# Turned one-hots from a broadcast table in the attention layer of a graph network

**Profiler page.** The page is one execution under the profiler, slowest core; times in us unless marked ns, Lnnn a source line. Parts: engine busy times, 40 slices in busy tenths (PEclk is TensorE's granted clock), DMA queues, the critical chain, the costliest instruction groups (busy, mean ns, idle before and its releaser), DMA issues. The chain is left out here.

```text
span 4781.6 us, 75466 instructions
## 1 busy us (share of the span) xinstructions
PE 3657.9 (76%) x15107; PEld 2688.7 (56%) x15108; DVE 2583.7 (54%) x10017; ACT 852.8 (18%) x2506; POOL 3217.9 (67%) x3404
## 2 busy tenths in 40 slices
PE   2366666666566666666799998998987988998988
PEld 2244444444444444444577777777774666666666
DVE  8544444444334443444466666666665766766765
ACT  4100000000011111111122222222221222322232
POOL 3477777777677777777677666666626777766762
PEclk7677787778899998999677777777777999999999
DMA  5544444444444444444344444444424555555552
GB/s 159 138 130 131 129 131 127 129 132 129 123 135 137 138 138 137 137 137 139 98 126 125 108 106 108 109 109 105 109 57 127 151 159 149 152 147 142 156 145 81
DMA packets 331910, 612.91 MB, mean 128 GB/s; under 512 B 84587, under 2 KB 217766, under 8 KB 331302
## 3 DMA queue, kind: packets, MB, share of 16 engines
q0 software_dynamic: 159744, 440.25, 35.0%
q1 hardware_dynamic: 152505, 153.21, 10.4%
q10 hardware_dynamic: 19056, 12.87, 1.0%
HBM read 542.07 MB, written 63.99 MB: 127 GB/s over the span
## 5 line engine op out<-in xcount | busy, mean ns | idle before, releaser
L582 POOL DMA_INDIRECT g_G<-t,srcI x1664 | 1586.1, 953 | 507.2 <-issue 507.2
L755 PE MATMUL g_ps<-g_G,g_oh 128*128 128x256 f32 x3328 | 1032.3, 461 | 476.1 <-DMA g_G<-t,srcI 370.5
L755 PEld LDWEIGHTS g_ps<-g_G,g_oh 128*128 128x128 f32 x3328 | 727.7, 229 | 745.6 <-issue 391.4
L876 POOL DMA_INDIRECT g_G<-t,srcI x832 | 796.0, 957 | 404.8 <-issue 242.0
L1463 POOL DMA_INDIRECT g_G<-t,srcI x832 | 793.8, 954 | 301.3 <-issue 253.0
L1806 PE MATMUL g_psA<-g_win,g_ohT 128*128 128x257 f32 x1664 | 544.2, 412 | 121.1 <-issue 57.0
L1215 PE MATMUL g_ps<-g_Gp,g_oh 128*128 128x264 f32 x1664 | 535.5, 485 | 12.2 <-issue 9.5
L1565 DVE CUSTOM_DVE_ANT_0 g_junk<-g_G,g_psA 128x257 f32<-128x257 f32 x832 | 348.3, 419 | 311.1 <-PE g_psA L1806 286.1
L1816 PE MATMUL g_ps<-g_G,g_oh 128*128 128x257 f32 x1664 | 506.3, 388 | 0.0
L636 DVE TENSOR_SCALAR g_oh<-iota,g_relx,g_wx 128x128 f32<-128x128 f32 x1664 | 451.4, 362 | 70.7 <-PE g_ps L755 46.4
L1215 PEld LDWEIGHTS g_ps<-g_Gp,g_oh 128*128 128x128 f32 x1664 | 393.2, 245 | 105.0 <-issue 13.1
(11 more groups left out here) (293 smaller groups left out, 4089.8 us busy)
## 6 DMA issues: line engine op xcount, KB each, us to landing
g_G<-t,srcI POOLq DMA_INDIRECT x3328
g_relb<-relrow SPq DMA_DIRECT2D x52, 512.0 KB, 5.7
g_own<-t SPq DMA_DIRECT2D x159, 128.0 KB, 2.3
t<-g_t SPq DMA_DIRECT2D x53, 132.0 KB
g_rec<-t SPq DMA_DIRECT2D x53, 132.0 KB
g_rec<-h SPq DMA_DIRECT2D x53, 128.5 KB, 2.7
x<-g_o SPq DMA_DIRECT2D x53, 128.5 KB
g_rec<-x SPq DMA_DIRECT2D x53, 128.5 KB, 2.7
```

The costliest lines, as they stand in the source:

```text
L582: pool.indirect_dma_start(G[:, b, u, :], None, table, IOA(ap=m.srcI[:, g * UW + u:g * UW + u + 1], axis=0)).then_inc(s_g[b][u // QW], 16)
L755: last = nc.tensor.matmul(ps[:, 0:D], oh[:, u, :], G[:, b, u, :], start=(u == 0), stop=(u == UW - 1))
L876: pool.indirect_dma_start(G[:, b, u, :], None, m.t3, IOA(ap=m.srcI[:, g * UW + u:g * UW + u + 1], axis=0)).then_inc(s_g[b], 16)
```

**Starting point.**

| what | value |
| --- | --- |
| time, median of 3 runs | 4785.55 us (4779.75 to 4789.32) |
| the profiled execution: its time, its span | 4783.71 us, 4781.6 us |
| stretch 2600 to 2850 us (attention layer), busy | TensorE 229.25, weight loads 182.04, VectorE 158.25, ScalarE 56.78, GpSimd 158.99 of 250 us |
| granted TensorE clock there; in 3700 to 4700 us (transformer layer) | 0.73; 0.98 |
| group bodies that VectorE ran in 2600 to 3400 us | 33 |
| one gather on GpSimd (0.95 us busy and 0.30 us between two) | 1.25 us |
| VectorE's wait for the transposes of W in the group from 2711 us | 5.28 us |
| transposes of oh on TensorE in the group from 2700 us | 8 in 1.27 us, 4 in 0.63 us, 4 in 0.63 us |
| a compare of 128 x 512 from relb (transformer layer) | 0.47 us |
| t4r's last step there ends, next to the node transposes' start | 2706.57 us, 2706.72 us |

**Task.**

```python
# attention layer: H = 4 heads of 64 columns
h = (x @ gat_W).reshape(n, H, C1)
logits = leaky_relu(a_src[src] + a_dst[dst], negative_slope=0.2)
alpha = _segment_softmax(logits, dst, n)
x1 = segment_sum(h[src] * alpha[:, :, None], dst) + gat_bias
x1 = _prelu(x1, prelu1_a)
q = x1 @ Wq + bq
k = x1 @ Wk + bk
# transformer layer
logits2 = einsum('ec,ec->e', q[d2], k[s2]) * scale
alpha2 = _segment_softmax(logits2, d2, n)
out = segment_sum(v[s2] * alpha2[:, None], d2) + x1 @ Wskip + bskip
```

**Modification.** In the attention layer the turned one-hots ohT are no longer transposed and copied: a table of int16 places (relrow, in DRAM) is broadcast to all partitions (relb, 512 KB a group), and VectorE compares it with the partition's number (turned_hot), after the node maxima. The scores of the next group move in front of the transposes of In and Out. win and relb are loaded two groups ahead; the row masks remain one ahead. ohx is dropped, and an extra window uses ohT. In both layers VectorE, TensorE and ScalarE carry the counts nwin and xb of a group to the body that needs them later (past), so that they are loaded once and not twice, but for the first bodies of each turn of the loop; TensorE loads the group's own counts after the matmul into psF in the attention layer.

```diff
--- before.py
+++ after.py
         G, Gp = sb("G", [P, NBW, UW, AGW]), sb("Gp", [P, 2, UW, AGW])
-        oh, ohT, ohx = sb("oh", [P, 2, UW, P]), sb("ohT", [P, UW, P]), sb("ohx", [P, UW, P])
+        oh, ohT = sb("oh", [P, 2, UW, P]), sb("ohT", [P, UW, P])
...
+        relb = sb("relb", [P, 2, UW * P], I16)
...
         mx, ls, m2, ab, sm, rs = (sb(n, [P, H]) for n in ("mx", "ls", "m2", "ab", "sm", "rs"))
-        psA, psP, psT, ps, psN, psO, psR = (psb("psA", [P, 512]), psb("psP", [P, 512]), psb("psT", [P, 2, 512]), psb("ps", [P, 512]),
-                                            psb("psN", [P, 512]), psb("psO", [P, 512]), psb("psR", [P, 512]))
+        psA, psP, ps, psN, psO, psR = (psb("psA", [P, 512]), psb("psP", [P, 512]), psb("ps", [P, 512]), psb("psN", [P, 512]),
...
         def passes(eng, body):
 
-            body(0, 0, 0, 0)
+            body(0, 0, 0, 0, None)
             with eng.Fori(0, (NGW - 1) // NLOOP) as t:
+                past = None
                 for j in range(1, NLOOP + 1):
-                    body(t * NLOOP + j, t * (NLOOP // NBW) + j // NBW, t * (NLOOP // 2) + j // 2, j % NBW)
+                    past = body(t * NLOOP + j, t * (NLOOP // NBW) + j // NBW, t * (NLOOP // 2) + j // 2, j % NBW, past)
+            past = None
             for k in range((NGW - 1) // NLOOP * NLOOP + 1, NGW + 1):
-                body(k, k // NBW, k // 2, k % NBW)
+                past = body(k, k // NBW, k // 2, k % NBW, past)
 
         def parts(k):
...
-            def ahead(k, r):
+
+            def window(k, r):
                 d0, = load_wide(nc, m, sp, k, ("d0",))
                 sp.dma_start(win[:, r, :], m.t3[bass.ds(d0, P), ROW:AGW]).then_inc(s_win[r], 16)
+
+            def row_masks(k, r):
                 sp.dma_start(mkr[:, r, :], m.rmask[bass.ds(k * (3 * (P + 1)), 3 * (P + 1))].partition_broadcast(H)).then_inc(s_mk[r], 16)
 
-            def body(k, kq, kh, b):
+            def body(k, kq, kh, b, past):
                 logits, agg, lead = parts(k)
                 if lead:
                     if agg:
-                        sp.wait_ge(s_pa, k)
                         sp.wait_ge(s_s2, k)
                         hold(m, sp)
-                    ahead(k + 1, (b + 1) % 2)
+                    row_masks(k + 1, (b + 1) % 2)
+                if not isinstance(k, int) or k + 2 < NGW:
+                    sp.wait_ge(s_pa, k + 1)
+                    hold(m, sp)
+                    window(k + 2, b % 2)
                 if logits:
                     d0, = load_wide(nc, m, sp, k, ("d0",))
                     nwin, xb = load_pack(nc, m, sp, k)
...
                             sp.dma_start(winx[:], m.t3[bass.ds(window_start(nc, d0, i), P), ROW:AGW]).then_inc(s_xwin, 16)
+                if not isinstance(k, int) or k + 2 < NGW:
+                    sp.wait_ge(s_s1, k + 1)
+                    hold(m, sp)
+                    places(k + 2, b)
                 if agg:
                     d0, last = load_wide(nc, m, sp, k - 1, ("d0", "last"))
                     nwin, xb = load_pack(nc, m, sp, k - 1)
...
             sp.sem_inc(s_st, ST)
-            ahead(0, 0)
+            for k in range(2):
+                places(k, k)
+                window(k, k)
+            row_masks(0, 0)
...
 
-            def extra_hot(k, i, fill):
+            def turned_hot(b, value, q):
+                dve.wait_ge(s_rb[b % 2], value)
+                hold(m, dve)
+                nc.vector.tensor_scalar(ohT[:, q * QW:q * QW + QW, :].rearrange("p u e -> p (u e)"),
+                                        relb[:, b % 2, q * QW * P:(q + 1) * QW * P], m.iotap[:, 0:1], None,
+                                        ALU.is_equal).then_inc(s_hT, 1)
+
+            def extra_turned(b, i, fill):
+                nc.vector.tensor_scalar(ohT[:].rearrange("p u e -> p (u e)"), relb[:, b % 2, :], m.steps[:, bass.ds(i, 1)],
+                                        m.iotap[:, 0:1], ALU.subtract, ALU.is_equal).then_inc(s_xoh, 1)
+                dve.wait_ge(s_xoh, fill + 1)
+                hold(m, dve)
+
+            def extra_hot(k, i, fill, ch):
                 nc.vector.tensor_scalar(relz[:], cols(m.relW, k), m.steps[:, bass.ds(i, 1)], None, ALU.subtract).then_inc(s_xch, 1)
-                dve.wait_ge(s_xch, fill + 1)
+                dve.wait_ge(s_xch, ch + 1)
                 for u in range(UW):
-                    last = nc.vector.tensor_scalar(ohx[:, u, :], m.iota[:], relz[:, u:u + 1], None, ALU.is_equal)
+                    last = nc.vector.tensor_scalar(ohT[:, u, :], m.iota[:], relz[:, u:u + 1], None, ALU.is_equal)
                 last.then_inc(s_xoh, 1)
                 dve.wait_ge(s_xoh, fill + 1)
...
                                                  ALU.add, ALU.max).then_inc(s_s1, 1)
                 if agg:
                     node_maxima(n1)
+                if lead:
+                    if agg:
+                        dve.wait_ge(s_agx, xb1 + 1)
+                        hold(m, dve)
+                    for q in range(NQ):
+                        turned_hot(b + 1, (kh + b % 2) * 16 + 16, q)
...
             for q in range(NQ):
+                turned_hot(0, 16, q)
+            for q in range(NQ):
                 one_hot(0, 0, q)
             passes(dve, body)
...
 
-            def turn_quad(src, q, s_to):
-                for u in range(q * QW, q * QW + QW):
-                    last = nc.tensor.transpose(psT[:, q % 2, (u % QW) * P:(u % QW) * P + P], src[:, u, :], m.ident[:])
-                last.then_inc(s_to, 1)
-
-            def turn_hot(k, b, q):
-                pe.wait_ge(s_oh, k * NQ + q + 1)
-                if q >= 2 or not (isinstance(k, int) and k == 0):
-                    pe.wait_ge(s_oT, k * NQ + q - 1)
-                hold(m, pe)
-                turn_quad(oh[:, b % 2], q, s_T)
-
             def score(k, kh, b, q):
                 if q == 0:
                     pe.wait_ge(s_win[b % 2], kh * 16 + 16)
-                pe.wait_ge(s_oT, k * NQ + q + 1)
+                pe.wait_ge(s_hT, k * NQ + q + 1)
                 hold(m, pe)
                 for u in range(q * QW, q * QW + QW):
...
                     nc.tensor.matmul(psO[:, 0:RW], lt[:, j, :], m.wqk[:, j, :], start=(j == 0), stop=False)
                 nc.tensor.matmul(psO[:, 0:RW], m.ones[0:1, :], m.bqk[:], start=False, stop=True).then_inc(s_prod, 1)
 
-            def body(k, kq, kh, b):
+            def body(k, kq, kh, b, past):
                 logits, agg, lead = parts(k)
                 b1 = (b - 1) % 2
                 nwin1, xb1, n1 = 1, 0, 0
                 if agg:
-                    nwin1, xb1 = load_pack(nc, m, pe, k - 1)
+                    nwin1, xb1 = past or load_pack(nc, m, pe, k - 1)
                     n1 = xb1 + (k - 1)
-                nwin, xb = load_pack(nc, m, pe, k)
 
                 def add(q):
                     if q == 0:
...
                             pe.wait_ge(s_xoh, xb + xb1 + i)
                             hold(m, pe)
-                            for q in range(NQ):
-                                if q >= 2:
-                                    pe.wait_ge(s_xoT, e0 * NQ + q - 1)
-                                    hold(m, pe)
-                                turn_quad(ohx, q, s_xT)
-                            pe.wait_ge(s_xoT, e0 * NQ + NQ)
                             pe.wait_ge(s_xwin, e0 * 16 + 16)
                             hold(m, pe)
                             for u in range(UW):
-                                last = nc.tensor.matmul(psA[:, u * H:u * H + H], ohx[:, u, :], winx[:], start=True, stop=True)
+                                last = nc.tensor.matmul(psA[:, u * H:u * H + H], ohT[:, u, :], winx[:], start=True, stop=True)
                             last.then_inc(s_xpa, 1)
                 if agg:
...
+                if lead:
+                    for q in range(NQ):
+                        score(k + 1, kh + (b % 2), b + 1, q)
                 if logits:
                     pe.wait_ge(s_s2, k + 1)
                     hold(m, pe)
                     nc.tensor.transpose(psB[:, 0], In[:], m.ident[0:H, 0:H])
                     nc.tensor.transpose(psB[:, 1], Out[:], m.ident[0:H, 0:H]).then_inc(s_bt, 1)
-                if lead:
-                    khn = kh + (b % 2)
-                    turn_hot(k + 1, b + 1, 0)
-                    turn_hot(k + 1, b + 1, 1)
-                    score(k + 1, khn, b + 1, 0)
-                    turn_hot(k + 1, b + 1, 2)
-                    score(k + 1, khn, b + 1, 1)
-                    turn_hot(k + 1, b + 1, 3)
-                    score(k + 1, khn, b + 1, 2)
-                    score(k + 1, khn, b + 1, 3)
                 if agg:
                     node_turn(n1)
                     node_multiply(n1)
...
-            def evict(to, q, count, s_from, s_to):
-                act.wait_ge(s_from, count + q + 1)
-                hold(m, act)
```

(75 more changed lines are left out.)

**Forecast.** The prediction took TensorE and VectorE in turn to set the attention groups' pace, and summed 4785.6 + 21 (attention groups) - 20 (transformer layer) - 3 (attention boundaries) = 4783 us, range 4745 to 4828.

**Effect.** Run time stayed within half a per cent, up by 0.12%.

The changed kernel took 4790.18 us (median of 42 runs, 4783.45 to 4796.55) beside 4784.72 us (42 runs, 4775.27 to 4799.15) for the kernel before, a ratio of 1.0012 with a 95% interval of 1.0007 to 1.0017. It is slower by about 5 us, which is the small sum of large terms. The profiled execution took 4797.58 us, of which 4795.8 us are its span; that is above all 42 timed runs.

A forecast was written before the change was run, and what follows sets the result against it.

The forecast's parts named there:

- The mechanism of the order: Attention layer: the 32 scores, 4.1 us, stand before In and Out; T comes 1.2 us later, t4r and node transposes follow.
- a mean of +0.4 us, times 52 groups +21 us: Attention layer groups: 1.2 us lost where VectorE was last, 0.2 us gained where TensorE was; estimated +21 us in all.
- 3 us more come at the attention layer's boundaries: Attention layer's loop boundaries: carried counts, sparing one of two register loads, save 3 us.
- the transformer layer's 20 us: Transformer layer, TensorE's 57 us of "issue" before scores: some 18 us are loop boundaries, carried counts save half the remainder, 20 us.
- The way to end slower that was named: Attention layer: TensorE's clock falls during scores, 1.4 us a group more; carried counts save nothing; 4880 us, or 4831 in a third.

**Why the prediction was right or wrong.**

The prediction was 4783 us, from 4745 to 4828, with faster and slower equally likely. Measured were 4790.18 us beside 4784.72 us before, slower by 0.12% (interval 0.07 to 0.17%). The time lay in the range by luck: each of the three terms of the forecast sum (+21, -20 and -3 us) was wrong by 14 to 26 us, and the errors cancelled down to a sum of the wrong sign.

A step here is the time from the transposes of W in one group to those in the next. Of the attention layer's 51 steps five cross the turn of the loop, and the other 46 are called ordinary.

**Main cause.** Two large parts cancel. The turned one-hots compared from the table, with the loads two groups ahead, took 1.03% off when they were the only part made (ratio 0.9897, about 49 us; by the medians 4737.41 us against 4789.66 us). Putting the scores in front of the transposes of In and Out gave it all back: with no counts carried the kernel with the scores in front took 4796.07 us and the one with them behind 4737.41 us, 59 us more; with the counts carried it was 4790.18 us against 4729.72 us, 60 us more. The carried counts took about 5 us off (4796.07 to 4790.18 us; the intervals of the two ratios overlap). In ratios to the kernel before: 0.9897 with the one-hots, 1.0020 with the order added, 1.0012 with the counts added. What is left over, 5 us, is smaller than what the place of TensorE's code made: with 48 transposes that are not run put ahead of the loop, the same kernel took 4762.65 us.

**The mechanism of the order was right.** The prediction said that the scores, now in front, would delay In and Out, that T, t4r and the node transposes would follow, and that VectorE's chain would then set the end of the group. The trace shows it: TensorE waits 4.6 us a group for t4r (146.1 us in 32 groups; 2.1 us in all before). With In and Out first again the ordinary step is 22.59 us and not 23.87 us. So the order costs 1.3 us a step: 0.9 us by the chain (the node transposes come 11.08 us after those of W and not 10.17 us, mean of 44 groups) and 0.4 us behind it, where the adds take less time with In and Out first (24 rows in 7.72 us and not 8.11 us in the mean; in two groups that were read, 8.22 us at a granted clock of 0.68 and 7.04 us at 0.79). The prediction weighed the two parts only together, and did not see that the change without this order would be worth 55 us (4729.72 us against 4784.72 us).

**First step that failed: "a mean of +0.4 us, times 52 groups +21 us".** This is the ordinary step of the attention layer, and it went from 23.98 to 23.87 us, -0.12 us, or -5 us in all. The sum took T 1.2 us later, a third of the groups losing 1.2 us by it and the others gaining 0.2 us, which by itself is a mean of +0.27 us and not +0.4. The third was right (VectorE was last in 13 of 44 groups before), but both prices were off. The delay of T was 0.97 us (6.76 us after the W transposes, 5.79 us before), since the scores, priced at 4.1 us, took 3.6 us. And where TensorE had been last it had started the node transposes 1.66 us after t4r's last step in the mean of 31 groups, against 0.15 us where VectorE was last: such a group gained 0.5 us and not 0.2. So the node transposes came at 11.08 us where they had come at 11.16 us. Why a row of scores costs a little less in one stream of 32 was not tested.

**Second step that failed: "3 us more come at the attention layer's boundaries".** The five steps across the loop's turn lost 4.0 us each (26.81 to 30.80 us), 20 us in all; with the 3 us gained that were forecast the kernel would have been faster, so this is what turned the sign. At the turn TensorE waited 3.27 and 3.71 us without a releaser, where it had waited 1.82 and 0.60 us. It is not the place of the register load (moved back in front, the turn step stays at 30.8 us) and not the carrying (with none it is 31.0 us; with the carrying alone on the kernel before it is 27.4 us). With 48 transposes put as code that is not run ahead of the loop, about the room of the turning code that had been taken out there, the second wait fell to 1.03 us and the turn step to 27.9 us, and the time to 4762.65 us. So the place of the loop in TensorE's code made 2.9 of the 4.0 us. The first wait stayed at 2.93 us, and the cause of the other 1.1 us stays open. The profile calls two of the DMA queues "instruction"; after, 2740 to 2750 us (packets, MB, share):

```profile
q8 instruction: 3, 0.05, 3.1%
q14 instruction: 5, 0.04, 1.1%
```

The Trainium skill says (Runtime: NRT & Kernel Launch, Instruction fetch mechanics) that instructions come in blocks of 16 KiB, ahead in sequence only, and that a taken branch to a block not at hand has to wait for a transfer. The waits without a releaser at each turn agree with it, and so does their change with the code's place. The packets do not settle it: 10 us around the same turn have the same 3 and 5 packets in the kernel with the moved code (2728 to 2738 us) and 2 and 4 in the kernel before (2730 to 2740 us), and no view here ties one packet to one wait.

**Third step that failed: the transformer layer's 20 us.** The prediction took TensorE's 57 us of "issue" before the scores, put 18 us of them down to the loop, and let carried counts save half of the other 39. The sign was right, but the changed kernel's layer is only 6.1 us shorter, and this "issue" fell by 4.3 us. The timeline of before shows why; around one turn of the loop:

```profile
3829.53 0.70 PE L1806 MATMUL g_psA<-g_win,g_ohT 128*128 128x257 f32 x2 [3.20 <-issue]
...
3857.02 1.22 PE L1806 MATMUL g_psA<-g_win,g_ohT 128*128 128x257 f32 x2 [6.49 <-issue]
```

The 57.0 us are 15 such waits and not one in each group: five of 6.2 to 6.8 us (32.8 us), one for each turn of the loop, six of about 3 us (18.3 us), eight groups apart and one step ahead of those, and four others (5.9 us). So 33 of the 39 us belonged to the loop's turn too, and stayed (33.8 us after). With no counts carried and the rest of the change made the waits came to 35.8 us in all, so those of 3 us went without the carrying. What the carrying did give is 0.4 us in most other steps (20.5 us with none, 20.1 us with it). Against it stands one wait of 2.2 to 2.5 us more in each pass of the loop, in a step of 23.1 to 23.4 us; with TensorE's code moved that step is gone and the layer another 11.1 us shorter. The same carrying on the kernel before gave 13.8 us. Here too the place of the code counts for as much as the loads.

**The way to end slower that was named** was that TensorE's clock would fall while the scores ran, up to 4880 us. It did not come. While the scores ran, the granted clock was 1.00, the level of 2.4 GHz (32 rows in 3.63 us, and 116.2 us for the 1024 rows of 2600 to 3400 us, the same price).

What stays open: whether the moved code saved instruction fetches, and at which places; what made the longer first wait at the attention layer's turn; whether another shift would gain more; and what In and Out first would take together with the moved code, which was not tried.

**What to carry to other kernels.**

When work is taken off the engine that seems to bound a stage, look at what the remaining work on it stands in front of: a short transpose that another engine's chain waits for goes first, and work that nobody needs until the next group goes into the wait behind it. Here that order alone was worth 60 us, more than the removal of the work (49 us). A wait for "issue" at a loop's turn that grows after an unrelated edit may be the place of the code: before a difference of half a per cent (0.57% here) is put down to the edit, shift the code by some instructions that are not run, and compare the steps group by group. And before a total of waits is shared out over the groups, see in the timeline in which groups they stand: 51 of 57 us here were 11 waits around the turns of a loop, and 41 of the 52 groups had none of them.

**What was not expected of the hardware.**

Moving TensorE's code by 48 transposes that are not executed changed the time by 27.5 us (0.57%), 20 us in one layer and 11 us in the next, by the profiles. The granted clock goes between 0.50 and 1.00, its two levels of 1.2 and 2.4 GHz, about once per group (2880 to 2960 us of the kernel before, the changed one and the one with In and Out first). There a step whose waits got 0.9 us shorter gained 1.3 us, with adds of 7.72 us for 24 rows in place of 8.11 us; in the two groups that were read the shorter adds ran at 0.79 and the longer at 0.68.
